# A decoder layer in one interleaved loop: the self attention's z products on the local attentions' banks, local attention and MLP in two parts each

## What was changed

The four z products leave self attention and become a part of their own (Z) in the orders of TensorE and ScalarE. They are written to the four banks of local 0 and local 1, each behind the step that last read the bank (the copy of v for the first bank of a local attention, the rotary products and squares for the second), and the local transposes of q and k wait until the z bank has been evicted. Local attention is cut into a head (A, B) up to the transposes of q and k and a tail (D, E) from the scores on, the MLP into a head (M, N) up to the transpose and a tail (O, P). M now runs in the round of A and D, O one round later. All four orders are new.

```diff
+LETTERS = ("ADMO", "BENP")
+SKEW = {"S": 1, "C": 2, "A": 3, "D": 3, "M": 3, "O": 4, "B": 4, "E": 4, "N": 5, "P": 5}
+Z_LAG = tuple(STEP * (SKEW[letter] - SKEW["S"]) for letter in "AB")
...
 ORDER_TENSOR = (
-    "MANAANMNMANMNMCSCBSSBCCSSBCCSABCACSCAASBBCSCBBSCSSCSASBCASSBABAB")
+    "OONAAONASPBPABPBCZSCBZSZZASACCSDBCBDCSEECSSCCSDSDCSDCSDEEMCCECME")
 ORDER_VECTOR = (
-    "MMNMNNNMAAAAAANMNMCCCBCCBBCCSSBBSSAAANBABBBACSSBBSSACSSBSSCMSCSSSSSCANSB")
+    "NNNONOAAAAPAPBBBBSSBCCSSCBACCODDCCDDESDSSEEDPESSSSSSEESSSDMSSMMCCMPCCSEC")
 ORDER_SCALAR = (
-    "AANMANMCSBCSSABSSBCABACCSBBAASSCCASSBBABBAABBAB")
+    "OAANSAPBABCBZBCZSZAZASBSBDSSDCDDEECCDDEEDCCEEEM")
 ORDER_GPSIMD = (
-    "ASMNMNNMCBASASABSAAABBABBBABBANBABCNCSMS")
+    "NANNSCBOBSSASAAAAABBBBBBAABDDEEPMMMSPSCC")
...
             def prepare_local():
                 pe.wait_ge(local_loaded, LOCAL_LOADED)
+                pe.wait_ge(SELF.z_ready, min(Z_LAG[0], STEP * B))
...
-                for g in range(G):
-                    bank = s.b0 if g % 2 else s.b1
-                    if not again(v):
-                        pe.wait_ge(wz_loaded[g], 16)
-                    if g == 0:
-                        pe.wait_ge(s.xT_ready, v + STEP)
-                    if g >= 2:
-                        pe.wait_ge(s.z_ready, v + 4 * (g - 1))
-                    nc.tensor.matmul(bank, s.kT[:, :], wz[:, 512 * g:512 * g + 512], start=True, stop=True)\
-                        .then_inc(s.z_psum, 4)
-                    yield
-                pe.wait_ge(s.z_ready, v + STEP)
                 yield from core16(s, v)
 
                 for n, (h0, hn) in enumerate(SETS):
                     bank = s.b0 if n % 2 else s.b1
+                    if n == 0:
+                        pe.wait_ge(s.z_ready, v + STEP)
...
+            def self_values(v):
+                s = SELF
+                for g in range(G):
+                    l = g // 2
+                    u = v - Z_LAG[l]
+                    if g == 0:
+                        pe.wait_ge(s.xT_ready, v + STEP)
+                    if not again(v):
+                        pe.wait_ge(wz_loaded[g], 16)
+                    if behind(v, Z_LAG[l] - STEP):
+                        if g % 2:
+                            pe.wait_ge(LOC[l].turned, u + STEP)
+                            pe.wait_ge(LOC[l].squares, u + STEP)
+                        else:
+                            pe.wait_ge(LOC[l].v_ready, u + STEP)
+                    nc.tensor.matmul(LOC[l].b1 if g % 2 else LOC[l].b0, s.kT[:, :], wz[:, 512 * g:512 * g + 512],
+                                     start=True, stop=True).then_inc(s.z_psum, 4)
                     yield
...
+            def z_gone(l, v, g):
+
+                w = v + Z_LAG[l]
+                if not isinstance(v, int) or w < STEP * B:
+                    pe.wait_ge(SELF.z_ready, w + 4 * g + 4)
+
+            def attention_head(l, v):
+                s = LOC[l]
+                if not again(v):
+                    pe.wait_ge(SELF.z_ready, min(Z_LAG[l], STEP * B))
...
                 pe.wait_ge(s.q_roped, v + STEP)
+                z_gone(l, v, 2 * l + 1)
...
                 pe.wait_ge(s.v_ready, v + STEP)
+                z_gone(l, v, 2 * l)
...
+            def attention_tail(l, v):
+                s = LOC[l]
                 pe.wait_ge(s.qT_ready, v + STEP)
...
-            def local_mlp(l, v):
+            def mlp_head(l, v):
...
+            def mlp_tail(l, v):
+                s = LOC[l]
                 pe.wait_ge(s.hT_ready, v + STEP)
```

More of the change, by code:

```diff
@@ L410, in decoder_kernel, with stages @@
         N_PREP_P = 3
-        def stages(eng, order, prepare_local, self_stage, cross_stage, local_attention, local_mlp):
+        def stages(eng, order, prepare_local, self_stage, cross_stage, attention_head, attention_tail, mlp_head, mlp_tail, self_values=None):
             def iteration(i):
                 parts = {}
[L416 to L419, removed]
+                if at(i, SKEW["S"]) is not None:
+                    parts["S"] = self_stage(at(i, SKEW["S"]))
+                    if self_values is not None:
+                        parts["Z"] = self_values(at(i, SKEW["S"]))
+                if at(i, SKEW["C"]) is not None:
+                    parts["C"] = cross_stage(at(i, SKEW["C"]))
                 for l in range(2):
[L421 to L424, removed]
+                    for letter, part in zip(LETTERS[l], (attention_head, attention_tail, mlp_head, mlp_tail)):
+                        v = at(i, SKEW[letter])
+                        if v is not None:
+                            parts[letter] = part(l, v)
                 weave(order, parts)
@@ L585, in self_stage @@
                     last.then_inc(s.av_psum, SET_UP[n])
+                    yield
+            def self_values(v):
[15 more added lines that the diff above has]
+                                     start=True, stop=True).then_inc(s.z_psum, 4)
                     yield
@@ L625, in cross_stage @@
                 yield
-            def local_attention(l, v):
+            def z_gone(l, v, g):
[3 more added lines that the diff above has]
+            def attention_head(l, v):
                 s = LOC[l]
+                if not again(v):
+                    pe.wait_ge(SELF.z_ready, min(Z_LAG[l], STEP * B))
                 pe.wait_ge(s.x_copied, v + STEP)
@@ L719, in local_mlp @@
                 yield
-            stages(nc.tensor, ORDER_TENSOR, prepare_local, self_stage, cross_stage, local_attention, local_mlp)
+            stages(nc.tensor, ORDER_TENSOR, prepare_local, self_stage, cross_stage, attention_head, attention_tail, mlp_head, mlp_tail,
+                   self_values=self_values)
         @block.scalar
@@ L751, in self_stage @@
                 yield
[L752 to L757, removed]
                 shifts(s, v)
@@ L761, in self_stage, with self_values @@
                     exps(s, v, g)
+                    yield
+            def self_values(v):
+                s = SELF
+                for g in range(G):
+                    bank = LOC[g // 2].b1 if g % 2 else LOC[g // 2].b0
+                    act.wait_ge(s.z_psum, v + 4 * g + 4)
+                    nc.scalar.activation(s.z[:, GH * g:GH * g + GH, 0:128], bank.rearrange("p (j n) -> p j n", j=GH), ACT.Copy)\
+                        .then_inc(s.z_ready, 4)
                     yield
@@ L832, in local_mlp @@
                 yield
-            stages(nc.scalar, ORDER_SCALAR, prepare_local, self_stage, cross_stage, local_attention, local_mlp)
+            stages(nc.scalar, ORDER_SCALAR, prepare_local, self_stage, cross_stage, attention_head, attention_tail, mlp_head, mlp_tail,
+                   self_values=self_values)
         @block.vector
@@ L1034, in local_mlp @@
                 yield
-            stages(nc.vector, ORDER_VECTOR, prepare_local, self_stage, cross_stage, local_attention, local_mlp)
+            stages(nc.vector, ORDER_VECTOR, prepare_local, self_stage, cross_stage, attention_head, attention_tail, mlp_head, mlp_tail)
         @block.gpsimd
@@ L1173, in local_mlp @@
                 yield
-            stages(nc.gpsimd, ORDER_GPSIMD, prepare_local, self_stage, cross_stage, local_attention, local_mlp)
+            stages(nc.gpsimd, ORDER_GPSIMD, prepare_local, self_stage, cross_stage, attention_head, attention_tail, mlp_head, mlp_tail)
 def kernel(**inputs):
```

## The program it belongs to

```python
# self attention: queries, keys and values are x itself; out_h = softmax(y_h y_h^T / sqrt(8)) @ x
o = jnp.einsum('bhts,bsc->bhtc', attn, x)            # 16 heads, each 128 wide
o.transpose(0, 2, 1, 3).reshape(b, t, nh * c) @ weight
...
# one local layer, twice
qkv = shift_token(x) @ wqkv
q, k = l2norm(q) * qs, l2norm(k) * ksc
q, k = rotary_xpos(q, k)
x = x + local_attention(q, k, v) @ wo                # causal, window 64
h = layernorm(shift_token(x)) * lg + lb
a, g = jnp.split(h @ w1 + b1, 2, axis=-1)
x = x + (a * jax.nn.gelu(g, approximate=False)) @ w2 + b2
...
x = _layernorm(x + self_attention(x, L0_attn_weight))
x = _layernorm(x + cross_attention(x, ctx_1024, ctx_1024, Wq, bq, Wk, bk, Wv, bv, Wo, bo))
x = _layernorm(x + two_local_layers(x))
```

## Baseline

| | before |
|---|---|
| median of 3 runs | 1524.27 us |
| the profiled execution's own time | 1524.53 us |
| its span | 1522.7 us |
| TensorE busy | 1378.5 us (91%) |
| VectorE busy | 1004.0 us (66%) |
| ScalarE busy | 952.8 us (63%) |
| GpSimd busy | 879.9 us (58%) |
| granted TensorE clock, mean of the execution | 0.962 |

### One profiled run, no edit

One profiled execution on the slowest core, in us unless ns is written; L12 is line 12 of the kernel. 1 busy time (PEld: TensorE's weight loads), 2 busy tenths in 40 slices (PEclk: granted clock), 3 DMA queues, 4 the chain that ended last, 5 costly groups with the idle time before them and its releaser, 6 DMA issues. The chain is left out here.

```text
span 1522.7 us, 38533 instructions
## 1 busy us (share of the span) xinstructions
PE 1378.5 (91%) x11993; PEld 939.0 (62%) x12088; DVE 1004.0 (66%) x2900; ACT 952.8 (63%) x2563; POOL 879.9 (58%) x1289
## 2 busy tenths in 40 slices
PE   5889999999999999999999999999999999998764
PEld 3455666666666666666666666666666666666553
DVE  2456677676766767767677677766776767667431
ACT  1246666766766666767666766776667667666542
POOL 1135665567666655666666557666655676666532
PEclk7699999999999999999999999999999999999975
DMA  5000000000000000000000000000000000000000
GB/s 150 8 5 5 5 7 6 5 3 5 2 5 5 5 5 5 3 3 3 5 5 5 5 4 5 2 5 5 5 5 5 3 5 2 5 5 3 3 3 4
DMA packets 22219, 12.47 MB, mean 8 GB/s; under 512 B 5878, under 2 KB 21024, under 8 KB 22176
## 3 DMA queue, kind: packets, MB, share of 16 engines
q1 hardware_dynamic: 21600, 10.90, 2.5%
q10 hardware_dynamic: 576, 1.05, 0.2%
HBM read 9.84 MB, written 2.10 MB: 8 GB/s over the span
## 5 line engine op out<-in xcount | busy, mean ns | idle before, releaser
L807 ACT ACTIVATE local_e<-local_ps,local_bias,local_rn 128x128 f32<-128x128 f32 x512 | 230.6, 521 | 20.4 <-DVE local_bias L981 20.3
L1138 POOL TENSOR_TENSOR local_rn<-local_sc,half_neg 128x8 f32<-128x8 f32 x128 | 212.7, 1662 | 7.5
L1156 POOL TENSOR_TENSOR local_e<-local_e,local_rd 128x512 f32<-128x512 f32 x128 | 133.0, 1039 | 133.5 <-DVE local_rd L985 132.3
L976 DVE TENSOR_REDUCE local_m<-local_ps 128x4 f32<-128x512 f32 x128 | 88.5, 691 | 103.8 <-PE local_ps L664 103.8
L583 PE MATMUL self_ps<-self_z,self_e 128*128 128x129 f32 x1024 | 147.2, 287 | 1.8 <-DVE self_y L910 0.7
L910 DVE SCALAR_TENSOR_TENSOR self_y<-self_ps,self_rd,self_y 128x128 f32<-128x128 f32 x448 | 133.2, 345 | 9.1
L583 PEld LDWEIGHTS self_ps<-self_z,self_e 128*128 128x128 f32 x1024 | 128.6, 195 | 16.1 <-issue 7.3
L1045 POOL TENSOR_SCALAR local_x<-local_out 128x256 f32<-128x256 f32 x32 | 12.9, 404 | 217.0 <-issue 217.0
L807 ACT ACTIVATION_READ_ACCUMULATOR local_e<-local_ps,local_bias,local_rn 128x1 f32 x512 | 137.6, 269 | 0.0
L962 DVE TENSOR_TENSOR local_cosp<-local_ps,cos_t 128x512 f32<-128x512 f32 x128 | 87.0, 679 | 70.5 <-ACT local_sq L790 70.5
L570 PE MATMUL self_ps<-wz,self_kT 128*128 128x512 f32 x256 | 129.4, 631 | 0.5 <-ACT self_kT L750 0.5
(11 more groups left out here) (174 smaller groups left out, 3435.2 us busy)
## 6 DMA issues: line engine op xcount, KB each, us to landing
self_xin<-x SPq DMA_DIRECT2D x32, 64.0 KB, 1.8
cross_cin<-ctx_in SPq DMA_DIRECT2D x32, 64.0 KB, 1.8
out<-local_out SPq DMA_DIRECT2D x32, 64.0 KB, 1.6
wqkv_s<-wqkv SPq DMA_DIRECT2D x2, 768.0 KB
wz<-w_heads ACTq DMA_DIRECT2D x4, 256.0 KB, 5.7
w_r<-w SPq DMA_DIRECT2D x2, 341.0 KB
con<-consts SPq DMA_DIRECT2D x1, 576.0 KB, 6.1
wo_s<-wo SPq DMA_DIRECT2D x2, 256.0 KB
```

Source lines behind the costliest of these rows:

```text
L807: nc.scalar.activation(s.e[:, a, p, :], bank[:, 128 * p:128 * p + 128], ACT.Exp, bias=s.bias[:, a, p:p + 1], scale=s.rq[:, a, p:p + 1], ac ...
L976: nc.vector.tensor_reduce(s.m[:, a, :], bank.rearrange("p (c t) -> p c t", c=LH // 2), AX.X, ALU.max, negate=True)\
L1138: nc.gpsimd.tensor_tensor(s.rn[:, heads], s.sc[:, heads], half_neg[:, 0:LH], ALU.pow).then_inc(done, 8)
L1156: nc.gpsimd.tensor_tensor(s.e[:, a, :, :], s.e[:, a, :, :], s.rd[:, a, :].unsqueeze(2).to_broadcast([128, LH // 2, 128]), ALU.mult)\
```

## On the chip

| | before | after |
|---|---|---|
| median of 4 runs | 1525.05 us | 1464.45 us (1461.45 to 1470.17) |
| the profiled execution's own time | 1524.53 us | 1470.17 us |
| its span | 1522.7 us | 1468.4 us |
| TensorE busy | 1378.5 us (91%) | 1337.5 us (91%) |
| VectorE / ScalarE / GpSimd busy | 1004.0 / 952.8 / 879.9 us | 1027.4 / 936.9 / 886.7 us |

The profiled execution after is the longest of its four, so the two traces show 54.3 us of it.

What follows compares the result with a forecast made beforehand. TensorE was taken to bound the full rounds. Terms of -1.19 + 0.5 + 0.1 gave -0.6 us a round, -17 us over 28 rounds, taken as -14 us: 1510 us, range 1485 to 1535 us.

Steps and rivals of the forecast that it cites:

- the three waits named: TensorE's waits for the normalised MLP input (0.56 us), gated hidden layer (0.32) and self transpose (0.31) a round, expected to go.
- The local transpose and its first product: Local attention on TensorE: side by side they idle about 0.8 us, 0.5 us a round more than before.
- the full round of 44.4 us: Length of a round before the change, from 18 rounds of waits in 800 us; 2.3 us of it idle.
- it can only win or lose idle time: 28 x 2.3 = 64 us at the very most.: TensorE in 28 full rounds: no product or eviction removed, so the gain is capped at 2.3 us idle a round.
- The removed waits: TensorE's three waits at the MLPs and self transpose get other work in front: 1.19 us a round won.
- The added waits: TensorE a round: 0.5 us at local attention's transpose and first product, plus 0.1 us on the way from cross attention.
- Cross attention's chain: Last cross product to local transpose, 6.1 us before: about 3.5 us of TensorE work left in it, 0.1 us added.
- The move of the z products: Z on local banks no longer holds up self scores and serves as filler; no traced wait freed, so zero.
- The rival: Cross chain keeps over 5 us, served late by VectorE and ScalarE: about 1547 us; chance of slower by over 0.5%: 0.24.

## Afterwards

### Why the kernel became 60 us faster, and the forecast said 14

The kernel takes 1464.45 instead of 1525.05 us (ratio 0.9605) mainly because TensorE's in-order stream was rearranged: the same 11993 matmuls stand in an order in which a full round takes 42.3 instead of 43.8 us (35.5 us over 26 rounds in the two traces), and the first five rounds take 18.8 us less. Of a full round's 1.44 us, 1.05 us are shorter waits between products that depend on other engines, and 0.4 us are the attention scores and masks. It is not the new banks by themselves: with the z products alone moved to the local banks, in the orders of before, the kernel took 1549.3 us and a full round 44.8 us; a new wait of 0.8 us for the rotated q was in it, and without it too the round would be no shorter than before.

What was right. TensorE bounds the full rounds, no product was removed, and the three waits named (for the normalised MLP input, the gated hidden layer and the local output ahead of the self transpose) are gone. The local transpose and its first product, now side by side, idle 0.81 us, as forecast.

Where it failed (the full round of 44.4 us, taken from the number of waits in 800 us, was 43.8 us by the starts; that changes little):

1. *"it can only win or lose idle time: 28 x 2.3 = 64 us at the very most."* The measured 60.6 us happen to lie below that, but the reason was wrong. The idle time stayed (189.50 of 200 us busy before, 189.76 after); the busy time of a round fell. The record of an f32 128x128 matmul lasts 0.27 us while the next may start 0.11 us behind it, so a short wait hides inside what is counted as busy. Before the change the last group of the MLP's first products started at 821.83 us and the products behind it, which wait for the gated hidden layer, at 822.97 us: 1.14 us where 0.66 us is packed, so 0.48 us lost, of which the table of waits shows 0.32 us.
2. *The removed waits (for the normalised MLP input, the gated hidden layer and the local output), 1.19 us a round.* Read by starts, the same three places cost 0.72 + 0.54 us (ahead of and behind the transpose of the normalised input), 0.48 us, and 0.47 + 0.20 us (ahead of and behind the self transpose), 2.4 us together. All of it went. This term was forecast at half its size.
3. *The added waits, 0.6 us.* Cross attention's chain, from its last product to the local transpose, was priced at 0.1 us, with 3.5 us of TensorE's work to cover it. It took 4.1 us with 2.9 us of packed work in it, and the local transpose starts 0.97 us behind the first of the two shift products before it, where 0.12 us is packed: 0.85 us lost. The output projection of local 1 loses 0.39 us to its transposed input, which was not foreseen. The first local product behind its transpose, 0.5 us more by idle time as forecast, grew by only 0.13 us by starts (0.87 to 1.00 us lost), since the shift product of before filled that gap less than it seemed. These take back 1.4 of the 2.4 us and leave about 1 us; the starts of all matmuls but scores and masks, summed over ten rounds, give 1.05 us a round, some 27 us over 26 rounds.
4. *No term for the scores.* The new order puts the cross head scores directly beside the turned self scores, and these use different rows of the array: they start 0.02 us apart and finish in 1.30 us. Before, the neighbours of the two attentions used the same rows. With another step put between them in the changed kernel, in two places, a round took 43.35 instead of 42.33 us and the kernel 1494.22 us, 29.8 us more. Of the 1.02 us a round, 0.3 us were two new waits, for the copy of the transposed q and for the cross exponentials; about 0.7 us is what the neighbours are worth. Not all of this is gain over before, which had its own neighbours: scores and masks together fell by 0.4 us a round, some 10 us.
5. *No term for the first rounds, 18.8 us.* The move of the z products was put at zero. The second round alone fell from 45.2 to 36.5 us. Before, TensorE waited 1.29 us for cross attention's maxima and 1.41 us for its exponentials there, the granted clock was 0.67 in that round, and the turned self scores took 2.08 us; after, with the z products between the self scores and the cross scores later, the waits for the maxima were 0.47 and 0.36 us and the longest one for the exponentials 0.81 us, the clock was 0.83, and the same scores took 1.13 us. The z products alone, in the orders of before, left the end of the first rounds where it was (212.9 against 212.2 us): the second round fell by 3.4 us and the third rose by as much. So the gain needs the other orders too. That gaps lower the clock and that this costs time is shown by the kernel before with eight products without a reader added in its first two rounds: 1520.96 instead of 1525.25 us, 4.3 us faster with more work. How much of the 18.8 us is the clock and how much the order is not separated.

The rival, cross attention's chain kept over 5 us, did not come true: it took 4.1 us, and the table load of 1.28 us was over 0.32 us before the Gelu's input was there.

What stays open: the price of the MLPs' place alone. Put side by side again, the kernel took 1676.06 us, but with new waits for cross attention (1.6 us) and for the self maxima (1.2 us) that are not the MLPs' own gaps. So the 1.05 us a round of shorter waits rest on the starts in the two traces alone; that neighbours on different rows save time is shown by a run, and their 0.4 us over the kernel before by the traces. Whether the new orders would pay without the new banks was not tried: with the z products back on self's banks they stood together ahead of the scores, and the kernel took 1685.28 us.

### What to carry to other kernels

In an engine that takes its work in order and is busy for 95% of the time, measure the room by the starts of its instructions against their packed spacing, not by its idle time. When two streams of partial-height products share TensorE, put those on different rows directly beside each other, and keep them away from full-height ones. The orders of several engines that wait for each other are one piece: parts of this change, tried alone or taken back alone, cost 26 to 221 us, so such a try tells little unless the handoffs around it are moved too.

### What the runs showed of the hardware

- The clock fell in full rounds, not only at the ends. With all z products ahead of the self scores, on the local banks, TensorE waited 0.87, 0.95 and 0.77 us, and the granted clock fell to 0.50 in the course of the second wait, for some 7 us of a round; 400 to 1200 us had 0.93. With the MLPs side by side it fell to 0.50 behind one wait of 1.20 us: two z products took 3.66 instead of 1.98 us. In the changed kernel two waits of 0.63 and 0.81 us, with the 0.3 us of a transpose between them, left it at 1.00. 48 us lay between z on self's banks and on the local ones in the same order, with clocks of 0.91 and 0.93.
- Work added in gaps can pay: with eight products without a reader added in the first two rounds, the first round ended 3.5 us earlier, and the granted clock from 16 to 20 us was 1.00 instead of 0.50.
- The records of the granted clock are not complete at the start: after the change the window of 5.1 to 35.7 us shows 1.00, but the two halves of a z product took twice the 1.02 us that they take at 2.4 GHz:

```profile
6.01 2.05 PE L599 MATMUL local_ps<-wz,self_kT 128*128 128x512 f32 x2 [0.48 <-ACT self_kT L782]
```

The durations decide.
